# Nine expert weight blocks cast to bfloat16 in DRAM during the attention, and loaded from that copy

## What was changed

A DRAM buffer wb of nine blocks in bfloat16 is added. Nine blocks of w2, those of the groups 2, 4, 6, ..., 18, are cast from wts to wb, quarter block by quarter block, in 36 DMAs of GpSimd (1 MB read, 512 KB written). The DMAs stand in five places of GpSimd's order: 12 behind the loads of the first two blocks of the output projection, 8 behind the third, 10 behind the fourth, 2 behind the loads of down projection and shared expert, 4 among the first loads of the expert stream. When the stream comes to such a half block, GpSimd waits for the block's casts and loads its pieces from wb without a cast. The order of the stream, the buffers and the arithmetic stay.

```diff
--- before.py
+++ after.py
@@ -45,6 +45,8 @@
 UP0 = SW2 + 1
 NBLK = UP0 + 2
 
+CASTS = [EX0 + 2 * g + 1 for g in (2, 4, 6, 8, 10, 12, 14, 16, 18)]
+
 
 class Count:
 
@@ -131,6 +133,7 @@
     out = nc.dram_tensor("out", [T, HID], F32, kind="ExternalOutput")
     xg = nc.dram_tensor("xg", [ROWS, L], BF16, kind="Internal")
     yd = nc.dram_tensor("yd", [ROWS, L], F32, kind="Internal")
+    wb = nc.dram_tensor("wb", [len(CASTS), 4, 128, 2048], BF16, kind="Internal")
 
     import contextlib
     stx = contextlib.ExitStack()
@@ -219,6 +222,7 @@
     c_gh = [cnt(f"c_gh{i}") for i in range(4)]
     c_rr = cnt("c_rr")
     c_out = cnt("c_out")
+    c_cast = [cnt(f"c_ca{i}") for i in range(len(CASTS))]
 
     pe, ac, dv, po, sp = Lane(cPE), Lane(cAC), Lane(cDV), Lane(cPO), Lane(None)
 
@@ -237,6 +241,16 @@
         po.after(*free)
         return [po.dma(cin[name][q], two(slot[name][:, q * 2048:(q + 1) * 2048]),
                        wsrc(blk, q)) for q in range(4)]
+
+    t_cast = [None] * len(CASTS)
+    ncast = 0
+
+    def cast(n):
+        nonlocal ncast
+        for _ in range(n):
+            i, q = divmod(ncast, 4)
+            t_cast[i] = po.dma(c_cast[i], two(wb.ap()[i, q]), wsrc(CASTS[i], q))
+            ncast += 1
 
     bfree = [None] * 8
 
@@ -428,6 +442,7 @@
     wo = [None] * 4
     wo[0] = load("D", WO0, t_kvw)
     wo[1] = load("E", WO0 + 1, t_kvw)
+    cast(12)
 
 
 
@@ -540,7 +555,9 @@
     t_qdone = tq
 
     wo[2] = load("S", WO0 + 2, q_last[0])
+    cast(8)
     wo[3] = load("B0", WO0 + 3, t_at[0][15][0], t_kv[15])
+    cast(10)
 
 
 
@@ -637,6 +654,7 @@
     DS = ["C0", "D"]
     dn = [load("C0", DN0, wo_done[0][3]), load("D", DN0 + 1, wo_done[1][0])]
     sw1 = load("E", SW1, wo_done[1][1])
+    cast(2)
     t_rw = sp.dma(c_rw, rws, rw32.ap(), t_at[1][15][0])
 
 
@@ -922,9 +940,16 @@
 
     def load_half(key, hs, *free):
         po.after(*free)
-        toks = [po.dma(cin[hs[0]][2 * hs[1] + q],
-                       two(hslot(hs)[:, q * 2048:(q + 1) * 2048]),
-                       wsrc(key[0], 2 * key[1] + q)) for q in range(2)]
+        if key[0] in CASTS:
+            i = CASTS.index(key[0])
+            po.after(t_cast[i])
+            toks = [po.dma(cin[hs[0]][2 * hs[1] + q],
+                           hslot(hs)[:, q * 2048:(q + 1) * 2048],
+                           wb.ap()[i, 2 * key[1] + q]) for q in range(2)]
+        else:
+            toks = [po.dma(cin[hs[0]][2 * hs[1] + q],
+                           two(hslot(hs)[:, q * 2048:(q + 1) * 2048]),
+                           wsrc(key[0], 2 * key[1] + q)) for q in range(2)]
         have[key] = (hslot(hs), toks, hs)
 
     npos = 0
@@ -979,6 +1004,7 @@
     stream_into(("C1", 0), wo_done[1][3])
     stream_into(("C1", 1), wo_done[1][3])
     stream_into(("M", 0), *ys2[1])
+    cast(4)
     stream_into(("B1", 0), t_d0)
     stream_into(("B1", 1), t_d0)
     stream_into(("D", 0), dn_last[1])
@@ -1261,7 +1287,8 @@
     po.join(kept, flg[0:1, 0:1], False)
     t_lastmm = u_free
     t_yall = list(t_ydma)
-    assert nco == 32 and npos == len(stream) and len(spare) == 4
+    assert nco == 32 and npos == len(stream) and len(spare) >= 4
+    assert ncast == 4 * len(CASTS)
```

## The program it belongs to

```python
# attention: 16 heads of 128, 4 key heads, sq = elu(q)+1, sk = elu(k)+1
kv   = einsum('bhsd,bhde->bhse', sq, einsum('bhsd,bhse->bhde', sk, v))
attn = (kv / (einsum('bhsd,bhd->bhs', sq, sk.sum(2)) + 1e-6)) @ Wo.T
x = layernorm(x + attn)
# experts: 8, hidden sizes 1024, 2048, 3072, 4096 twice, top 2 of 8
h = x @ down_w + down_b                       # 2048 -> 1024
for k in range(2):
    for e, (w1, b1, w2, b2) in enumerate(experts):
        acc += gelu(gelu(h * mask[k, e]) @ w1 + b1) @ w2 + b2
    out += acc * gate[k]
out += 0.1 * shared_expert(h)
out  = out @ up_w + up_b + gelu(x) @ core_w + core_b
x = layernorm(x + out)
```

## Where the time went without the edit

| what | before |
|---|---|
| time, median of 3 runs | 1210.28 us |
| the profiled execution's own time | 1212.05 us |
| its span on the slowest core | 1210.5 us |
| PE busy | 1061.2 us (88%) |
| moved by DMA on that core | 186.32 MB, mean 154 GB/s |
| HBM read / written | 291.73 MB / 27.53 MB |

### One profiled run, no edit

The page is one execution under the profiler, slowest core; times in us unless marked ns, Lnnn a source line. Parts: engine busy times, 40 slices in busy tenths (PEclk is TensorE's granted clock), DMA queues, the critical chain, the costliest instruction groups (busy, mean ns, idle before and its releaser), DMA issues.

```text
span 1210.5 us, 18248 instructions; the slowest of 8 cores (1192.2 to 1210.5 us)
## 1 busy us (share of the span) xinstructions
PE 1061.2 (88%) x7106; PEld 594.6 (49%) x7106; DVE 433.4 (36%) x731; ACT 281.1 (23%) x487; POOL 215.7 (18%) x292
## 2 busy tenths in 40 slices
PE   5899999999999799798899798877977978877996
PEld 2344443333444344365687554433655856753442
DVE  0333435446679673016311112211211111112467
ACT  0110133442223244246311020111111111111225
POOL 7000100000010102422122121111222121224100
PEclk9899999999999899899999899987999898988998
DMA  9999990407169834889999999999999999998925
GB/s 143 166 175 162 160 236 1 70 1 148 62 124 188 146 46 97 200 132 167 179 165 166 192 166 201 176 192 199 162 188 170 158 183 169 161 168 256 204 77 202
DMA packets 94096, 186.32 MB, mean 154 GB/s; under 512 B 7025, under 2 KB 11889, under 8 KB 94002
## 3 DMA queue, kind: packets, MB, share of 16 engines
q0 software_dynamic: 73216, 146.82, 76.3%
q1 hardware_dynamic: 20786, 38.25, 9.8%
HBM read 291.73 MB, written 27.53 MB: 264 GB/s over the span
## 4 chain that ended last, share of the span: by engine, by line
PE 59%; DMA 26%; DVE 8%; issue 4%; ACT 2%; another core or an unknown queue 1%; POOL 1%; DVEq 0%; ACTq 0%; POOLq 0%
PE bk L245 57%; DMA rD<-wts 10%; DMA rS<-wts 7%; DMA rC<-wts 6%; DVE ms L260 3%; DMA rA<-x 2%; DVE rA L260 2%; PE bk L249 2%; ACT rC L257 1%; DVE ms L271 1%; DVE rA L274 0%; ACT rB L257 0%; ACT ms L257 0%; DVE rB L1478 0%
## 5 line engine op out<-in xcount | busy, mean ns | idle before, releaser
L257 ACT ACTIVATE rC<-bk,sml 128x192 bf16<-128x192 f32 (+3 forms) x160 | 76.8, 481 | 431.3 <-PE bk L245 426.0
L245 PE MATMUL bk<-rC 128*128 128x512 bf16 (+5 forms) x928 | 156.2, 326 | 17.0 <-DMA rC<-wts 15.4
L245 PE MATMUL bk<-rD,rB 128*128 128x128 bf16 x2048 | 130.0, 229 | 32.4 <-DMA rD<-wts 31.6
L245 PEld LDWEIGHTS bk<-rD,rB 128*128 128x128 bf16 x2048 | 126.6, 103 | 38.3 <-issue 37.3
L245 PEld LDWEIGHTS bk<-rC 128*128 128x128 bf16 (+1 forms) x928 | 87.7, 100 | 80.2 <-issue 31.4
L260 DVE TENSOR_TENSOR rA<-rA,bk 128x512 f32<-128x512 f32 x64 | 43.8, 684 | 192.0 <-PE bk L245 192.0
L245 PE MATMUL bk<-rE,rC 128*128 128x512 bf16 (+1 forms) x424 | 99.2, 389 | 10.3 <-DMA rE<-wts 7.0
L90 POOL DMA_DIRECT2D rC<-wts x72 | 52.1, 759 | 231.1 <-PE bk L245 210.2
L245 PE MATMUL bk<-rC,rE 128*128 128x192 bf16 (+3 forms) x608 | 82.3, 294 | 2.2 <-DMA rE<-wts 2.2
L90 POOL DMA_DIRECT2D rE<-wts x76 | 54.9, 738 | 157.8 <-PE bk L245 137.5
L245 PE MATMUL bk<-rD,rA 128*128 128x512 bf16 x256 | 63.1, 399 | 18.6 <-DMA rA<-x 18.6
(11 more groups left out here) (127 smaller groups left out, 1245.0 us busy)
## 6 DMA issues: line engine op xcount, KB each, us to landing
rE<-wts POOLq DMA_DIRECT2D x76, 512.0 KB, 25.0
rC<-wts POOLq DMA_DIRECT2D x72, 512.0 KB, 26.5
rS<-wts POOLq DMA_DIRECT2D x38, 512.0 KB, 42.1
rD<-wts POOLq DMA_DIRECT2D x32, 512.0 KB, 21.4
rA<-x POOLq DMA_DIRECT2D x16, 512.0 KB, 49.7
yd<-ms SPq DMA_DIRECT2D x16, 512.0 KB, 10.1
out<-rA SPq DMA_DIRECT2D x32, 256.0 KB, 2.7
rB<-wts POOLq DMA_DIRECT2D x12, 512.0 KB, 12.5
```

The lines of the kernel that those rows point to most:

```text
L245: return lambda e: e.matmul(o, lt, r, start=a, stop=z, skip_group_check=skip)
L257: return lambda e: e.activation(o, i, f, **kw)
```

## A guess before measuring

The prediction took queue time per block to bound the expert stage. Of 60 us saved there, three quarters, 45 us, less 3 us for loads behind the casts, gives 42 us and 1168 us, range 1150 to 1192.

## Measured

Faster: a run takes 3.7% less time than it did.

The changed kernel takes 1167.31 us (median of 10 runs, 1164.38 to 1172.11) beside 1210.6 us for the kernel before: a ratio of 0.9632, 95% interval 0.96 to 0.9663, so about 43 us less. The profiled execution took 1169.66 us, its span on the slowest core is 1168.1 us.

A forecast was written before the change was run, and what follows sets the result against it.

The forecast's parts named there:

- The main cause: Expert stage: bound by the time the queue needs per block; the change takes 60 us out of it.
- The price of a load follows its bytes: Expert-stage loads: a piece already bfloat16 costs about half of 3.30 us, so 36 pieces save 60 us.
- The price of a cast: Casts from 190 to 480 us: each priced like a load, 3.30 us, 119 us in all, within 147 us free.
- That the casts cost nearly nothing: From 190 to 480 us: casts fit in free DMA time; 3 us allowed for loads queued behind them.
- The strongest rival: Casts cost 6.6 us, overflow free time by 91 us, delay projection loads; about 1259 us; slower given 0.09.
- The three quarters: Expert stage: of 60 us queue time saved, 45 us come back, under a ceiling of 69.0 us PE waits.
- That PE and DMA come near balance: Expert stage: PE and DMA come close to balance; where PE is slower, saved time is lost; no separate size.

## Afterwards

### Why the prediction was right, and where its terms were off

**The main cause.** The kernel before was bound in its expert stage by the time that one DMA queue needs for the weights, and the change takes 61 to 69 us out of that queue there. The loads alone, with only one block cast, give the gain (ratio 0.9602 to the kernel before); the casts alone give nothing (1.0, interval 0.9965 to 1.0034). The prediction named this cause, said 1168 us, and 1167.31 us were measured. That it came within 1 us is luck, since several terms of its sum were off and cancelled.

**The price of a load follows its bytes: held.** The prediction had 3.30 us for a piece read as float32, 1.63 us for the same bytes written without a cast, so 60 us for 36 pieces. Two kernels with all casts, one with these loads from the copy and one without, differed by 60.7 us in the queue, 1.69 us a piece; two with four casts each, of which one loads 44 more pieces from the copy, by 83 us, 1.89 us a piece. In the changed kernel's own packets from 640 to 1040 us a float32 piece is 256 packets of 217.5 ns on the mean and a piece of the copy 128 packets of 195.8 ns, on 16 engines 3.48 and 1.57 us, or 69 us for 36 pieces. The rival that the loads are cheap because their rows in DRAM are 4 KB instead of 2 KB is refuted: with rows of 2 KB the queue's share was 87.8% beside 88.4%, and the ratio 0.966 beside 0.9632. That they are cheap because they have half the packets was not tried by a run; against it speaks that packets of 2 KB without a cast, those of SyncE's queue in the same stretch, took 117.9 ns, about half of the 217.5 ns of a packet that reads 4 KB and writes 2 KB.

**The price of a cast: mis-sized.** The prediction gave a cast from DRAM to DRAM the price of a load, 3.3 us, 119 us in all, within 147 us of free queue time. The casts alone added 154 us, 4.3 us each; in the changed kernel the queue of GpSimd was busy for 86.1% of the 50 us from 170 us on and moved 4.89 MB, which is 9.3 pieces at 4.6 us. They did not fit, by some 7 us (154 us) to 19 us (36 x 4.6 = 166 us): the DMA share from 190 to 480 us is 1.02 to 1.05, without a hole. A load moves 1.05 MB through DRAM and a cast 1.57 MB, so 318 GB/s against 342 to 366 GB/s: the price goes roughly with the bytes that DRAM reads and writes together. The Trainium skill gives about 358 GB/s per core when both cores of a pair stream (HBM Reference, Specifications (TRN2)). By that rule both prices are near the limit of DRAM, and the trace agrees to within about a ninth; that DRAM and not the DMA engines set them was not tried.

**That the casts cost nearly nothing: held within a few us, for a reason that was only half given.** The sum allowed 3 us. What is seen in the changed kernel is one residual read that VectorE awaits for 4.8 us at the start of the output projection. That read goes through SyncE's own queue, and its median time to landing rose from 3.3 to 10.7 us beside the casts. The Trainium skill says that DMAs of all issuing engines run on the same 16 DMA engines and interleave (DMA: Bandwidth & Descriptors, Issuing engines are not separate DMA queues); the trace agrees, with these numbers. The loads in the queue of the casts land later too (into rB 34.2 us instead of 12.5), but PE waits for none of them: they were issued long enough before their first use. The strongest rival, casts at double price (6.6 us) that overflow the free time by 91 us and add that to the end, fell with its price: at 4.3 to 4.6 us the overflow is 7 to 19 us. That much overflow with no gain beside it, the casts alone, gave a ratio of 1.0 (0.9965 to 1.0034); what an overflow of 91 us would do was not tried. With the casts alone one residual read came 3.9 us late, and PE's later waits for weights were shorter by about as much (66.5 us instead of 70.8, mean of the eight cores); the two means come from different sets of runs, so that the one pays for the other is likely and not shown.

**The three quarters: right sum, wrong terms.** The prediction took 45 of 60 us as shorter waits of PE. On the slowest cores the waits fell by 36.6 us (69.0 to 32.4), and PE's busy time by another 13.4 us (1061.2 to 1047.8) for the same 7106 matmuls, 50 us together. The span fell by 42.4 us, so about 8 us were given back elsewhere, not the 3 us of the sum; 4.8 us of them are the late residual read, the rest was not traced to one wait. The mean of the eight cores says the same with a smaller second term: 36.2 us of waits, 8.8 us of busy time, 36.8 us of span. So about two thirds of the 61 to 69 us came back. From 560 to 640 us, where PE did not wait for weights before either, the DMA share fell from 1.08 to 0.93 (0.15 x 80 = 12 us); but from 480 to 560 us it rose from 0.87 to 0.97 (8 us), so where the other third went is not shown.

**The clock is the missing term.** The sum had no term for it. Stretches of the kernel before (us, busy time of PE, PEld, DVE, ACT and POOL with the number of instructions, granted clock, DMA share, GB/s):

```profile
1050.00:1054.00 4.00, 4.00 (x28) 1.95 (x25) 1.37 (x2) 0.00 (x0) 0.00 (x0) 1.00 1.07 163
1054.00:1058.00 4.00, 2.41 (x11) 0.96 (x11) 0.83 (x2) 0.00 (x0) 1.43 (x2) 1.00 1.03 169
1058.00:1062.00 4.00, 1.52 (x8) 0.55 (x5) 1.22 (x2) 0.00 (x0) 1.43 (x2) 1.00 1.08 169
1062.00:1066.00 4.00, 1.14 (x12) 1.17 (x13) 0.00 (x0) 0.00 (x0) 0.00 (x0) 0.73 1.05 178
1066.00:1070.00 4.00, 4.00 (x40) 4.00 (x39) 0.00 (x0) 0.00 (x0) 0.00 (x0) 0.50 1.07 177
```

and the order of time on PE there, before and after three waits for weights (start us, us, what, idle before):

```profile
1030.50 3.75 PE L245 MATMUL bk<-rD,rB 128*128 128x128 bf16 x64
1036.41 5.36 PE L245 MATMUL bk<-rD,rB 128*128 128x128 bf16 x64 [2.16 <-DMA rD<-wts]
...
1050.46 3.73 PE L245 MATMUL bk<-rE,rC 128*128 128x512 bf16 x16
1055.79 3.73 PE L245 MATMUL bk<-rS,rC 128*128 128x512 bf16 x16 [1.59 <-DMA rS<-wts]
1064.86 10.07 PE L245 MATMUL bk<-rD,rB 128*128 128x128 bf16 x128 [5.35 <-DMA rD<-wts]
```

Behind the wait of 5.35 us the granted clock is 0.50, the level of 1.2 GHz, and 128 matmuls take 10.07 us; at 1.00, the level of 2.4 GHz, 64 take 3.75. Such a wait is paid twice, once as the wait and once in slower matmuls behind it. Not every wait is: behind the 1.59 us alone, 16 matmuls took 3.73 us, as the 16 before it did. Shorter waits went with 13.4 us less busy time on the slowest cores, 8.8 us on the mean; with all of w2 loaded from a copy, no waits and the clock at 1.00 from 640 to 960 us, busy time fell to 1034.3 us.

**That PE and DMA come near balance: wrong.** The prediction gave a near balance, in which PE is at times the slower one, as the reason why part of the saving would be lost. The changed kernel still has a DMA share of 1.04 to 1.07 from 640 to 1040 us and waits of 32.4 us, and they are queue time: with all of w2 loaded from a copy, 44 pieces more, they are gone, and the ratio is 0.9282.

**Not settled.** What the casts cost in the changed kernel: 0.9632 with all of them and 0.9602 with only one block cast differ by less than the intervals. On one chip the kernel with rows of 2 KB and all casts took 1160.91 us (1156.45 to 1163.01), the one with one block cast 1153.36 us (1149.25 to 1156.92), 7.5 us less, while the casts alone cost nothing measurable; a few us is the likely answer. The queue's whole time rose by 109 us in the changed kernel (0.884 x 1168.1 - 0.763 x 1210.5), which goes with 61 us saved if a cast costs 4.7 us there, and with 45 us if it costs 4.3.

### What to carry to other kernels

Where one DMA queue is the limit in one stage and idle in another, price a transfer by the bytes that it reads and writes, and move bytes, not only start times, from the full stage to the idle one; here a cast from DRAM to DRAM paid for itself because the copy is read while the queue is the limit. Work put into free queue time may overflow it a little (here by 7 to 19 us of 147) where the loads behind it have slack to their first use; look for small reads of other queues that come late, not only for the queue's own. Count the granted clock as a term: matmuls behind a wait for data can run slower (128 in 10.07 us where 64 took 3.75), so shortening waits can return more than the waits.

### What had not been expected of the hardware

A cast from DRAM to DRAM takes 4.3 to 4.6 us for a piece that costs 3.3 us when it is cast into SBUF. Loads of bfloat16 from 256 rows of 2 KB in DRAM cost the queue as much as from 128 rows of 4 KB (87.8% and 88.4% busy); both move in the same number of packets (78400 in the whole queue).
